# Output projection in 16-bit halves, layer-norm moments by accumulators, and GpSimd summing squared sines

### What does this kernel compute?

```python
x = layernorm(x + attention(x))          # hidden 512, 16 heads, 8 kv heads, head size 32
x = layernorm(x + ffn(x))                # 4-bit weights, 4096 wide, gelu(gate) * up, then down
# attention: rotary q, k; normalised; projected on 16 random directions; features sin, cos
kv  = einsum('bhsf,bhsd->bsfd', kp, v)   # sums over heads, not over tokens
out = einsum('bhsf,bsfd->bhsd', qp, kv)
return out.reshape(b, s, HID) @ Wo.T + bo
```

### What was edited?

The output projection's weights and its turned operand are split into a high and a low 16-bit half, and three products of halves replace the product in 32 bits; ScalarE and GpSimd split the weights, ScalarE with VectorE (rows 0, 1) or GpSimd (rows 2, 3) the operand. The moments of both layer norms come from `accum_out`: the row sum from the residual addition, the sum of squared deviations from a ScalarE Square with the mean as its bias. GpSimd sums the squared sines of units 0, 1, 4 and 5 by halving additions, where VectorE reduced them and ScalarE added a constant. In the last chunk all turns are half turns (40 turns in all), the second norm of rows 0 and 1 is spread over the last turns, and rows 2 and 3 each have a chain of their own. Four weight units instead of five are unpacked ahead of the turns.

```diff
...
+O_SCALE = 8.0
+ATT_SCALE = SCORE_SCALE / (O_SCALE * W_SCALE)
...
-HALF_TURNS_FROM = 1
+HALF_TURNS_FROM = 0
...
+        wo_halves = carve(ZC, 0, 2 * KT * HID, F16).rearrange("p (h k n) -> p h k n", h=2, k=KT)
+        ot = carve(ZC, 4 * KT * HID, 2 * 2 * KT * P, F16).rearrange("p (b h n) -> p b h n", b=2, h=2)
...
-        ot = OT[:, :].rearrange("p (b n) -> p b n", b=2)
+        ot32 = OT[:, :].rearrange("p (b n) -> p b n", b=2)
...
+            def scores(u):
+                pool.wait_ge(sin2_ready, u + 1)
+                terms, span = dif[:, u % 4, :].rearrange("p (n e) -> p n e", e=E), E // 2
+                while span > 1:
+                    own_scores.done(nc.gpsimd.tensor_tensor(terms[:, :, 0:span], terms[:, :, 0:span], terms[:, :, span:2 * span],
+                                                            ALU.add))
+                    span //= 2
+                nc.gpsimd.tensor_tensor(score[:, u, :], terms[:, :, 0], terms[:, :, 1], ALU.add).then_inc(dif_used_pool, 1)
+                pool.wait_ge(dif_used_pool, POOL_UNITS.index(u) + 1)
+                nc.gpsimd.tensor_scalar(score[:, u, :], score[:, u, :], SCORE_SHIFT, None, ALU.add).then_inc(score_ready, 1)
...
+            def wo_low(_):
+                pool.wait_ge(wo_hi, 1)
+                nc.gpsimd.tensor_tensor(wo_halves[:, 1], wo, wo_halves[:, 0], ALU.subtract).then_inc(wo_lo, 1)
+            def turned_low(rt):
+                pool.wait_ge(ot_kept, rt - TT // 2 + 1)
+                nc.gpsimd.tensor_tensor(ot[:, rt % 2, 1, :], ot32[:, rt % 2, :], ot[:, rt % 2, 0, :],
+                                        ALU.subtract).then_inc(ot_lo_pool, 1)
...
-            def rescore(u):
-                act.wait_ge(dif_used, u + 1)
-                nc.scalar.activation(score[:, u, :], score[:, u, :], ACT.Copy,
-                                     bias=SCORE_SHIFT).then_inc(score_ready, 1)
+            def wo_split(k):
+                if k == 0:
+                    act.wait_ge(wo_loaded, 16)
+                    act.wait_ge(value_ready, 2)
+                    act.wait_ge(job_ready, QK_JOBS)
+                nc.scalar.activation(wo[:, k, :], wo[:, k, :], ACT.Copy, scale=W_SCALE).then_inc(wo_scaled, 1)
+                act.wait_ge(wo_scaled, k + 1)
+                last = nc.scalar.activation(wo_halves[:, 0, k, :], wo[:, k, :], ACT.Copy)
+                if k == KT - 1:
+                    last.then_inc(wo_hi, 1)
...
             def turned(rt):
                 act.wait_ge(sum_ready, rt + 1)
                 ge(act, att_ready, rt - 1)
-                nc.scalar.activation(ot[:, rt % 2, :], row_bank[rt], ACT.Copy).then_inc(ot_ready, 1)
+                nc.scalar.activation(ot[:, rt % 2, 0, :], row_bank[rt], ACT.Copy, scale=O_SCALE).then_inc(ot_hi, 1)
+                if rt >= TT // 2:
+                    nc.scalar.activation(ot32[:, rt % 2, :], row_bank[rt], ACT.Copy, scale=O_SCALE).then_inc(ot_kept, 1)
...
-            def deviation(half, norm):
-                act.wait_ge(variance_ready, 1 if norm == 1 else 2 + half)
-                nc.scalar.activation(stat[:, 44 + 2 * half:46 + 2 * half], stat[:, 32 + 2 * half:34 + 2 * half], ACT.Sqrt,
-                                     scale=-1.0).then_inc(deviation_ready, 1)
+            def spread(n):
+                norm, rt = divmod(n, TT)
+                act.wait_ge(mean_ready, n + 1)
+                nc.scalar.activation(row_bank[rt], rows[:, rt, :], ACT.Square, bias=stat[:, S_MEAN + rt:S_MEAN + rt + 1],
+                                     accum_out=stat[:, S_SQUARES + rt:S_SQUARES + rt + 1]).then_inc(spread_ready, 1)
+            def deviation(of_rows, norm):
+                act.wait_ge(spread_ready, norm * TT + of_rows.stop)
+                nc.scalar.activation(stat_of(S_DEV, of_rows), stat_of(S_SQUARES, of_rows), ACT.Sqrt,
+                                     bias=stat[:, S_EPS:S_EPS + 1], scale=4.0 / HID).then_inc(deviation_ready, 1)
...
-            deviation(0, 2)
             for rt in (0, 1):
                 standardise(rt)
-            deviation(1, 2)
-            standardise(3)
+            for rt in (2, 3):
+                spread(TT + rt)
+                deviation(range(rt, rt + 1), 1)
...
-            def moments(rt, psum, scale):
-                own.done(nc.vector.scalar_tensor_tensor(rows[:, rt, :], psum, scale, rows[:, rt, :], ALU.mult, ALU.add))
-                own.done(nc.vector.bn_stats(stat[:, 6 * rt:6 * rt + 6], rows[:, rt, :]))
-                nc.vector.memset(scratch, 0.0)
-                own.done(nc.vector.bn_aggr(stat[:, 24 + 2 * rt:26 + 2 * rt], stat[:, 6 * rt:6 * rt + 6]))
...
+            def mean(of_rows):
+                nc.vector.tensor_scalar(stat_of(S_MEAN, of_rows), stat_of(S_SUM, of_rows), -1.0 / HID, None,
+                                        ALU.mult).then_inc(mean_ready, len(of_rows))
+            def add_to_rows(rt, psum, scale):
+                own.tick(nc.vector.scalar_tensor_tensor(rows[:, rt, :], psum, scale, rows[:, rt, :], ALU.mult, ALU.add,
+                                                        accum_out=stat[:, S_SUM + rt:S_SUM + rt + 1]))
             def add_attention(rt):
                 dve.wait_ge(rows_biased, rt + 1)
                 dve.wait_ge(att_ready, rt + 1)
-                moments(rt, row_bank[rt], SCORE_SCALE)
...
+            def newton_step(of_rows, v):
+                own.wait()
+                for rt in of_rows:
+                    y, t = stat[:, S_ROOT + rt:S_ROOT + rt + 1], stat[:, S_STEP + rt:S_STEP + rt + 1]
+                    own.tick(nc.vector.tensor_scalar(t, y, y, stat[:, v + rt:v + rt + 1], ALU.mult, ALU.mult))
+                for rt in of_rows:
+                    y, t = stat[:, S_ROOT + rt:S_ROOT + rt + 1], stat[:, S_STEP + rt:S_STEP + rt + 1]
+                    own.wait(but=len(of_rows) - 1)
+                    own.tick(nc.vector.scalar_tensor_tensor(y, t, -3.0, y, ALU.add, ALU.mult))
...
+            def variance(of_rows, norm):
+                dve.wait_ge(spread_ready, norm * TT + of_rows.stop)
+                own.tick(nc.vector.tensor_scalar(stat_of(S_VAR, of_rows), stat_of(S_SQUARES, of_rows), -4.0 / HID, -4.0 * LN_EPS,
+                                                 ALU.mult, ALU.add))
...
+            def refined_root(of_rows, deviations):
+                y, t, v4, dev = [stat_of(base, of_rows) for base in (S_ROOT, S_STEP, S_VAR, S_DEV)]
+                dve.wait_ge(deviation_ready, deviations)
+                own.done(nc.vector.reciprocal(y, dev))
+                if len(of_rows) == 1:
+                    own.done(nc.vector.tensor_scalar(t, y, y, v4, ALU.mult, ALU.mult))
+                else:
+                    own.done(nc.vector.tensor_tensor(t, y, y, ALU.mult))
+                    own.done(nc.vector.tensor_tensor(t, t, v4, ALU.mult))
                 own.done(nc.vector.scalar_tensor_tensor(y, t, 3.0, y, ALU.add, ALU.mult))
...
+            def last_rows():
+                add_ffn(range(2, 3))
+                add_ffn(range(3, 4))
+                variance(range(2, 3), 1)
+                refined_root(range(2, 3), 2)
+                shift(range(2, 3)).then_inc(shift_ready, 1)
+                variance(range(3, 4), 1)
+                refined_root(range(3, 4), 3)
+                standardise(3).then_inc(out_ready, 1)
+            def turned_low(rt):
+                dve.wait_ge(ot_hi, rt + 1)
+                nc.vector.scalar_tensor_tensor(ot[:, rt % 2, 1, :], row_bank[rt], O_SCALE, ot[:, rt % 2, 0, :],
+                                               ALU.mult, ALU.subtract).then_inc(ot_lo, 1)
...
             def project_o(rt):
                 if rt == 0:
-                    pe.wait_ge(wo_loaded, 16)
-                pe.wait_ge(ot_ready, rt + 1)
-                for kt in range(KT):
-                    last = nc.tensor.matmul(row_bank[rt], ot[:, rt % 2, kt * P:(kt + 1) * P], wo[:, kt, :],
-                                            start=kt == 0, stop=kt == KT - 1)
+                    pe.wait_ge(wo_lo, 1)
+                if rt < TT // 2:
+                    pe.wait_ge(ot_lo, rt + 1)
+                else:
+                    pe.wait_ge(ot_kept, rt - TT // 2 + 1)
+                for a, h in HALVES:
+                    if a == 1 and rt >= TT // 2:
+                        pe.wait_ge(ot_lo_pool, rt - TT // 2 + 1)
+                    for kt in range(KT):
+                        last = nc.tensor.matmul(row_bank[rt], ot[:, rt % 2, a, kt * P:(kt + 1) * P], wo_halves[:, h, kt, :],
+                                                start=(kt == 0 and a + h == 0), stop=(kt == KT - 1 and a == 1))
                 last.then_inc(att_ready, 1)
...
-POOL_ORDER = [("dif", 3), ("product", 0), ("product", 1), ("product", 4), ("product", 5), ("rows_bias", 0), ("rows_bias", 1),
-              ("rows_bias", 2), ("rows_bias", 3), ("product", 8), ("product", 9), ("product", 12), ("product", 13)]
```

(96 more changed lines are left out.)

75 lines of the change are left out of this document (44 added, 31 removed).

### What does the profiler show before the change?

The page is one execution under the profiler, slowest core; times in us unless marked ns, Lnnn a source line. Parts: engine busy times, 40 slices in busy tenths (PEclk is TensorE's granted clock), DMA queues, the critical chain, the costliest instruction groups (busy, mean ns, idle before and its releaser), DMA issues.

```text
span 357.1 us, 5191 instructions; the slowest of 8 cores (352.3 to 357.1 us)
## 1 busy us (share of the span) xinstructions
PE 342.7 (96%) x1870; PEld 194.2 (54%) x1870; DVE 311.7 (87%) x626; ACT 179.3 (50%) x277; POOL 27.8 (8%) x21
## 2 busy tenths in 40 slices
PE   7999999999989999999999999999999999999990
PEld 2468679699666744444444444444444444455760
DVE  2399799899898999999999999999999999999565
ACT  4384556635436545544465454446545444654343
POOL 3200781700000000000000000000000000000000
PEclk9995999999999999999999999999999999999996
DMA  6986000005101333322313332232433223220003
GB/s 139 277 245 224 1 31 2 1 4 170 62 32 48 111 107 107 130 70 108 117 60 117 120 118 81 98 117 68 112 116 119 85 92 119 62 85 2 0 2 117
DMA packets 17545, 32.86 MB, mean 92 GB/s; under 512 B 1904, under 2 KB 2288, under 8 KB 17392
## 3 DMA queue, kind: packets, MB, share of 16 engines
q1 hardware_dynamic: 17520, 32.53, 29.0%
HBM read 31.48 MB, written 1.05 MB: 91 GB/s over the span
## 4 chain that ended last, share of the span: by engine, by line
DVE 46%; PE 25%; issue 17%; ACT 7%; DMA 2%; SPq 2%; ACTq 0%; DVEq 0%
DVE weights L766 9%; PE bank L927 8%; DVE zone_c L808 5%; DVE zone_a L777 4%; PE bank L938 4%; PE bank L953 4%; PE bank L908 3%; DVE zone_d L783 3%; DVE zone_c L801 3%; DVE zone_c L812 3%; DVE fp_bits L759 3%; DVE weights L777 2%; ACT codes L444 2%; DVE zone_b L777 2%; ACT zone_c L464 2%
## 5 line engine op out<-in xcount | busy, mean ns | idle before, releaser
L953 PE MATMUL bank<-x_transposed,zone_a 128*128 128x512 f16 (+1 forms) x360 | 64.8, 336 | 1.0 <-DVE zone_c L812 1.0
L953 PE MATMUL bank<-x_transposed,weights 128*128 128x256 f16 (+1 forms) x384 | 64.7, 326 | 0.9 <-issue 0.6
L493 ACT ACTIVATE zone_d<-zone_c 128x512 f16<-128x512 f32 (+1 forms) x39 | 21.6, 554 | 84.8 <-DVE zone_c L812 84.8
L766 DVE SCALAR_TENSOR_TENSOR weights<-fp_bits,scale_ring 128x1024 f32<-128x1024 fp8e5 x48 | 58.4, 1217 | 0.2
L953 PEld LDWEIGHTS bank<-x_transposed,weights 128*128 128x128 f16 x384 | 37.3, 98 | 28.0 <-issue 3.3
L953 PEld LDWEIGHTS bank<-x_transposed,zone_a 128*128 128x128 f16 x360 | 35.0, 98 | 30.0 <-issue 1.7
L953 PE MATMUL bank<-x_transposed,zone_b 128*128 128x512 f16 x192 | 42.7, 379 | 0.0
L963 PE MATMUL bank<-weights,zone_d 128*128 128x512 f16 x144 | 33.7, 379 | 0.0
L963 PE MATMUL bank<-zone_a,zone_d 128*128 128x512 f16 x144 | 33.2, 379 | 0.0
L801 DVE SCALAR_TENSOR_TENSOR zone_c<-zone_c,bank 128x512 f32<-128x512 f32 (+1 forms) x39 | 22.9, 588 | 10.2 <-ACT zone_c L464 10.0
L444 ACT ACTIVATE codes<-code_ring 128x512 uint8<-128x512 uint8 x48 | 29.7, 619 | 3.3 <-DMA code_ring<-codes 2.4
(11 more groups left out here) (101 smaller groups left out, 455.6 us busy)
## 6 DMA issues: line engine op xcount, KB each, us to landing
code_ring<-codes SPq DMA_DIRECT2D x48, 256.0 KB, 3.0
scale_ring<-scales SPq DMA_DIRECT2D x48, 256.0 KB, 2.7
zone_a<-wqkv SPq DMA_DIRECT2D x8, 256.0 KB, 9.6
zone_a<-xblk SPq DMA_DIRECT2D x4, 256.0 KB, 6.9
rows<-x_rows SPq DMA_DIRECT2D x1, 1024.0 KB, 15.1
wo_rows<-wo SPq DMA_DIRECT2D x1, 1024.0 KB, 17.6
out<-rows SPq DMA_DIRECT2D x4, 256.0 KB, 2.1
rotary_table<-table SPq DMA_DIRECT2D x1, 512.0 KB, 8.1
```

The lines of the kernel that those rows point to most:

```text
L766: nc.vector.scalar_tensor_tensor(by_nibble(two(W32, u, UW)), by_nibble(two(BITS, u, UW).bitcast(F8)), FP4_BITS * FFN_SCALE, two(SCL, u, UC ...
L953: last = nc.tensor.matmul(ps[:, lo:hi], hidden_weight(c, m, kt, a, nt), xt[:, h, kt, lo:hi], start=(kt == 0 and a + h == 0), stop=(kt == K ...
```

### What were the times without the change?

| what | value |
|---|---|
| three runs, median | 359.05 us (357.69 to 380.59) |
| profiled execution | 358.85 us |
| its span, slowest core | 357.1 us |
| TensorE busy | 342.7 us (96%) |
| VectorE busy | 311.7 us (87%) |
| ScalarE busy | 179.3 us (50%) |
| GpSimd busy | 27.8 us (8%) |
| granted TensorE clock, cores | 0.977 to 0.995 |

### Faster or slower?

The kernel now needs 1.9% more time.

The changed kernel takes 365.2 us (median of 4 runs). In runs on the same chip the ratio to the kernel before is 1.0186, 95% interval 1.0134 to 1.0237. So it is slower by about 6.7 us, where 2 us less was forecast. Some executions ran at a lower clock on some cores (377 us and more on this chip) and the comparisons leave them out; on the chip of the last two experiments nearly all of them did, so those two are read from their stages and waits, not from their times.

What follows compares the result with a forecast made beforehand. TensorE was taken to bound the kernel. Gains of 2 us by the feed-forward start and 0.7 at the end, less 0.5 for moved units, gave about 2 us: 356.7 us, range 353.5 to 360.5 us.

Steps and rivals of the forecast that it cites:

- The forecast had 5.6: Output projection: two row tiles in 16-bit halves take TensorE about 5.6 us instead of 7.03; both pairs save about 3.
- The forecast had 0.7: Kernel end: last standardisation at 353.6 instead of 354.3 us, despite the 1.28 us table load no longer hidden; 0.7 us gained.
- That TensorE bounds the kernel: Output projection to last down product: TensorE hardly idles, so work removed or waits added move the end almost one for one.
- where I put 3.2: GpSimd's sum of squared sines: 3.2 us for one tile, 13 us for four.
- where I put 5.1: Low half of the output weights, 2048 elements, on GpSimd: adds 5.1 us.
- The first step that failed: Head sum after the first projection: waiting for GpSimd eats part of the 3 us saving, leaving 1.5 to 2 us.
- 71 to 73 us was forecast: GpSimd reaches the second tile's products at about 71 to 73 us; the next head sum began at 72.51 us before.
- The second failed step: Feed-forward turns: VectorE's slack covers the units moved by one turn, at most 0.5 us lost.
- The strongest way to the other side: Head sums: each GpSimd sum takes 5 us, not 3.2, and the kernel takes 362 us; no separate chance given.
- its 5 us of longer waits: Head sums wait 5 us longer for GpSimd's products if each strided sum takes 5 us rather than 3.2.

Runs made afterwards that it cites:

- the last two experiments: Changed kernel without most of the output weights' low half: 369.1 us; kernel before with only the sums of units 0, 1, 4, 5 on GpSimd: 365.0 against 365.4 us.

### Why was the prediction wrong?

The forecast was 2 us faster; the kernel became 6.7 us slower (ratio 1.0186). Following TensorE from the first head sum to the end, stage by stage, as medians of the cores, the change costs 7.2 us: 305.9 us before, 313.1 after. The items are these.

- **Main cause: GpSimd has too much to do ahead of its second batch of products (5.5 us).** Its sums of squared sines and the low half of the output weights together end too late. On the slowest core TensorE stands 3.3 us for a product, and its clock falls: the next head sum has a granted clock of 0.83 and takes 8.6 instead of 7.1 us. With the sums put back on VectorE alone, the stretch from the first head sum to the normalised rows falls from 32.2 to 26.7 us, and the kernel to a ratio of 1.0109. With the weights' low half left out and the sums kept on GpSimd it falls to 27.1 us. With the sums moved in the kernel before, and nothing else, that stretch is unchanged on seven of eight cores; on the one that starts its head sums earliest it is 1.6 us longer. So the main wait comes of the load, not of either item. The sums also hold up the first head sum, by 1.0 to 1.3 us on four cores of the changed kernel, which then run it at a lower clock.
- **The gain of the projection is real (3.4 us) and does not make up for it.** Two row tiles take 5.34 instead of 7.03 us, twice. The forecast had 5.6.
- **One weight unit moved behind the start of the turns: 2.6 us.** VectorE unpacks it in turn 2 and is then late with the low halves of rows 2 and 3; TensorE waits 2.0 us for them at turn 4, and more behind. With five units ahead again, turns 2 to 7 take 23.8 instead of 26.4 us, as before the change, and the ratio is 1.0118. This loss and that of turns 0 and 1 below are not independent: with five units ahead and the sums on VectorE both, turns 2 to 7 gain their 2.6 us, turns 0 and 1 take 12.5 us instead of 10.1, and the ratio is 1.0045 (0.9995 to 1.0095).
- **The extra half turn in the last chunk: 2.1 us.** With it taken out, turns 8 on take 217.20 us, as before, instead of 219.36. Two half turns occupy TensorE about as long as a full one (2 x 2.78 against 5.34 us), so its matmuls cost next to nothing; but VectorE is still in the full turn ahead of the half turn, and TensorE waits 2.4 us where it waited 0.5. What the half turns make room for at the end is worth 3.1 us: with that one turn whole again the end took 14.8 instead of 11.7 us and the kernel 365.4, where the changed kernel takes 365.2.
- **The new moments ahead of turn 0 and in turn 1: 1.3 us.** ScalarE's steps have a fixed order. It squares the rows of tile 3 before it takes the first gate product, and takes it 2.4 us after TensorE began it (95.70 and 98.14 us) instead of 1.5 us: 0.9 us. The iteration for the root of rows 2 and 3 on VectorE takes 2.7 instead of 2.4 us, and TensorE waits for these rows: 0.4 us. Turns 0 and 1 take 10.15 instead of 8.88 us. This is read from the traces; no kernel was run with the old moments and all else changed.
- **The end: 0.9 us gained.** The forecast had 0.7, with the table load on the path, and both came.

5.5 - 3.4 + 2.6 + 2.1 + 1.3 - 0.9 = 7.2 us, the 7.2 measured; as each item is the difference of a stage, that they add up proves none of them.

Now the steps of the prediction. That TensorE bounds the kernel and that what keeps it waiting moves the end was right. The durations were nearly right: one unit's sum takes 3.45 us on GpSimd (62.98 to 66.43) where I put 3.2, the weights 4.08 where I put 5.1.

The first step that failed was that the next head sum waits only a little, at most 1.5 us, for GpSimd. When GpSimd reaches the product was right: 71 to 73 us was forecast, and it began at 71.76. But this was set against 72.51 us, where the head sum began before the change. Two terms were left out: the product itself takes 1.92 us and was done at 73.69, and the shorter projection lets TensorE ask for it at 70.50. That makes the 3.3 us. The step also took the wait as idle time only, and left out that TensorE comes out of it at a lower clock: 1.5 us more in the head sum behind it on the slowest core, 1.7 in the median. The one experiment that puts only the sums back gives the price of the step, 5.5 us, where at most 1.5 was counted. The page "TensorE: Matmul & The Clock Gate" of the Trainium skill (Part 1: The HAM clock gate) says that the array's clock follows how busy it has lately been and has two levels, 1.2 and 2.4 GHz; the trace agrees: the 24 matmuls that took 4.45 us after a wait and 2.78 us otherwise lie between the two levels, as one would have it when the clock changes in the middle of them.

The second failed step was "VectorE's slack covers the moved unit, at most 0.5 us lost". The moved unit cost 2.6 us. VectorE is busy 92% of the long middle, 200 of 217 us before the change, but the slack is there as an average; in the half turns of the first chunk, where VectorE was put behind by one unit, TensorE waited for it. The half turn that the change adds (2.1 us) and the new moments (1.3 us in turns 0 and 1) were not in the sum at all. From turn 0 on the kernel lost 6.0 us before its end gained 0.9.

The strongest way to the other side was named (TensorE waiting for GpSimd's products), but at a price of 5 us per sum that did not come; the wait came at 3.45 us per sum. The idle 9 us of GpSimd were filled by 2 × 3.45 us for the first batch's sums and 4.08 us for the weights before the second batch's sums came on top, as the forecast's own terms also have it. And the projection, being shorter, asks for the product 1.7 us sooner. That its 5 us of longer waits lie near the 5.5 us measured is luck, as they were to come from slower sums.

One thing was not forecast and reached TensorE nowhere on the slowest core: VectorE's small operations beside GpSimd's products, 1.87 us instead of 0.16. The page "SBUF — State Buffer" of the Trainium skill (Who interferes with whom) says that a VectorE instruction with two SBUF inputs, or in a two-port mode, shares a port with GpSimd and stands until the other is through. The traces agree: a `tensor_scalar` and a `tensor_tensor` of VectorE from SBUF lasted 1.87 and 1.76 us, about as long as one product (1.92), and its subtraction for the weights 2.77 instead of 1.22 us, while those with one input in PSUM (0.69 us) kept their length.

### What carries over to other kernels?

Count the whole queue of a helper engine up to the end of the result that the bounding engine asks for, not up to its start and not each new item against the idle time; and shift the instant of asking by what the bounding engine gains. Look for slack where the stage is narrow (half turns, first turns), not in the average share. And where TensorE bounds the stage, price a wait of some 2 us at its length plus about 1.5 us for the lower clock that may follow; where the clock fell, the matmuls behind it took 1.5 to 1.7 us longer in most of these traces, and 2.9 us at most in the changed kernel (a first head sum of 17.48 instead of 14.56 us).

### What did the hardware show that I had not expected?

- Whether the clock falls behind a wait is not settled by the wait's length. In the changed kernel it fell after all six waits of 2.0 to 4.7 us ahead of the third head sum and after neither of the two of 0.7 and 0.9 us; yet on four cores it was at the lower level behind a wait of only 1.0 to 1.3 us ahead of the first head sum, and behind the wait of 2.4 us in the last chunk on one core alone. In the kernel with the sums back the same wait in the last chunk was followed by a lower clock on four cores, which needed 220.8 to 220.9 us from turn 8 on, and by the full clock on the other four, which needed 219.2 to 219.4.
- A lower clock costs time only where TensorE is what the others wait for. Behind the wait of 2.0 us at turn 4 it fell on six of the eight cores of the changed kernel, and turns 2 to 7 took 26.4 us on all eight.
- GpSimd's halving sum of 1024 values to 64 took 3.45 us with its added constant; the plain subtraction of 2048 values took 4.08 us, 2.0 ns per value per partition.
- The hold-up goes both ways: on core 1 of the changed kernel GpSimd's small addition took 1.33 instead of 0.37 us while VectorE was at the weights (1.22 us). This lay ahead of the product that TensorE waited for, so here it did reach TensorE, by up to 1 us of the 4.68 us.

```profile
68.14 1.22 DVE L842 TENSOR_TENSOR weights<-weights 128x1024 f16<-128x1024 f32 x1
...
68.25 1.33 POOL L411 TENSOR_SCALAR misc<-misc 128x64 f32<-128x64 f32 x1
...
71.72 9.01 PE L999 MATMUL bank<-misc,zone_b 128*128 128x128 f32 x64 [4.68 <-POOL zone_b L419]
```
